# A two-layer decoder on one core: softmax reciprocals transposed ahead of the value products, a logarithm moved between exponentials, and B rows spread one turn sooner

## The diff under test

Four edits, all of order but one. The transpose of the reciprocals is issued in the fourth turn, just ahead of the value products, instead of at the start of the fifth; so that it does not touch the bank that the values of its own sequence go to, its output lies in the other sequence's bank. ScalarE copies the result after the first of the four exponentials of turn five instead of after the fourth. The logarithm of the norm is issued ahead of the fourth exponential of turn eight instead of after it; the exponential that follows it stays where it was. In the state loop TensorE spreads the B row of a state that follows a GpSimd state one turn sooner.

```diff
@@ -206,7 +206,8 @@
         HID, EOUT, LOGITS = [ps[:, 4, :], P], [PT, MS, ps[:, 2, :]], ps[:, 3, :]
         FHID, FOUT = ps[:, 1, :], ps[:, 1, :]
         O = [ps[:, 2, :], ps[:, 3, :]]
-        O_PV, O_R, O_PROJ = ([o[:, i * 128:(i + 1) * 128] for o in O] for i in (0, 1, 3))
+        O_PV, O_PROJ = ([o[:, i * 128:(i + 1) * 128] for o in O] for i in (0, 3))
+        O_R = [o[:, 128:256] for o in (O[1], O[0])]
 
         def tiles(bank):
             return bank.rearrange("p (s d) -> p s d", d=DM)
@@ -472,8 +473,9 @@
                 for j in range(HALVES):
                     skip(j)
                 for n in range(STATE + 2):
-                    if (1 if before is None else len(SPREAD)) <= n + 1 < STATE and n + 1 in DVE_STATES:
-                        spread_bc(g, n + 1)
+                    ahead = n + 1 if n + 1 in DVE_STATES else n + 2
+                    if (1 if before is None else len(SPREAD)) <= n + 1 < STATE and n in DVE_STATES:
+                        spread_bc(g, ahead)
                     for j in range(HALVES):
                         if Y_LAG <= n * HALVES + j < SUMS + Y_LAG:
                             add_y(n * HALVES + j - Y_LAG)
@@ -600,7 +602,7 @@
                 for k in range(NS - 1):
                     scores(k)
                 for k in range(steps + TURN_X - QUADS + 1):
-                    for delay, work in ((TURN_R, transpose_r), (PROJECT_O, out_proj), (TURN_X, transpose_seq)):
+                    for delay, work in ((PROJECT_O, out_proj), (TURN_X, transpose_seq)):
                         i = due(k, delay, chain)
                         if i is not None:
                             work(i)
@@ -613,6 +615,7 @@
                         transposes(k)
                     i = due(k, VALUES, chain)
                     if i is not None:
+                        transpose_r(i)
                         values(i)
                     if following is not None and chain == ["x0"]:
                         for i in CONV_TAPS.get(k - steps, ()):
@@ -844,6 +847,10 @@
                     if k >= NP:
                         after_step(act, chain, g, "t", k - NP)
                     for h_ in range(HQ):
+                        if h_ == HQ - 1 and due(k, SEED, chain) is not None:
+                            log_of(due(k, SEED, chain))
+                        if h_ == 1 and due(k, TURN_R, chain) is not None:
+                            copy_r(due(k, TURN_R, chain))
                         ex = nc.scalar.activation(prob[k % NP][:, h_, 0:keys], S[k % NS][:, h_ * keys:(h_ + 1) * keys], ACT.Exp,
                                                   bias=n_max[k % NP][:, h_:h_ + 1],
                                                   accum_out=p_sum[i % 2][:, q * HQ + h_:q * HQ + h_ + 1])
@@ -853,11 +860,14 @@
                     after_seq(act, chain, g, "rp", i)
                     nc.scalar.copy(r_T[i % 2][:, :], O_R[i % 2]).then_inc(at[chain[i // SG], "rT"], 1)
 
-                def seed(i):
-
+                def log_of(i):
                     l, s = ATTN[chain[i // SG]]["layer"], i % SG
                     act.wait_ge(ln_var[l], g * SG + s + 1)
                     nc.scalar.activation(ln_log[:, s:s + 1], var_eps[:, s:s + 1], ACT.Ln).then_inc(ln_logd[l], 1)
+
+                def seed(i):
+
+                    l, s = ATTN[chain[i // SG]]["layer"], i % SG
                     act.wait_ge(ln_logd[l], g * SG + s + 1)
                     nc.scalar.activation(y0[:, s:s + 1], ln_log[:, s:s + 1], ACT.Exp, scale=-0.5).then_inc(ln_seed[l], 1)
 
@@ -889,10 +899,14 @@
                 for k in range(steps + TURN_X - QUADS + 1):
                     if k < steps:
                         exps(k)
+                    elif due(k, SEED, chain) is not None:
+                        log_of(due(k, SEED, chain))
                     i = to_project(k, chain)
                     if i is not None:
                         take_qkv(i)
-                    for delay, work in ((TURN_R, copy_r), (SEED, seed), (TURN_X, copy_x)):
+                    if k >= steps and due(k, TURN_R, chain) is not None:
+                        copy_r(due(k, TURN_R, chain))
+                    for delay, work in ((SEED, seed), (TURN_X, copy_x)):
                         i = due(k, delay, chain)
                         if i is not None:
                             work(i)
```

## What the kernel has to compute

```
x = layernorm(x + mamba(x))              # 256 channels, 16 states, scan over 128 tokens
x = layernorm(x + attention(x, ctx))     # "x0": 16 heads of 8, 120 context rows
x = layernorm(x + experts(x))            # 8 routed experts (top 2), one shared
x = layernorm(x + self_attention(x) + x) # "s1": 128 keys
x = layernorm(x + attention(x, ctx))     # "x1": 120 context rows
x = layernorm(x + quantised_ffn(x))

# mamba, for each state n and each token t
h[n] = exp(dt[t] * A[n]) * h[n] + dt[t] * x[t] * B[t, n]
y[t] = sum_n h[n] * C[t, n]
# attention, for each head
p = exp(scores - max(scores)); o = (p @ v) / sum(p); out = concat(o) @ w_o
# layernorm
(x - mean) / sqrt(var + eps)
```

## Baseline

| | before |
|---|---|
| median of 3 runs | 896.62 us (895.41 to 898.45) |
| profiled execution | 899.04 us, span 896.7 us |
| PE (TensorE) busy | 775.6 us, 86% |
| DVE (VectorE) busy | 700.8 us, 78% |
| ACT (ScalarE) busy | 525.2 us, 59% |
| POOL (GpSimd) busy | 417.4 us, 47% |
| chain that ended last | PE 47%, DVE 29%, ACT 12%, issue 8%, POOL 3% |

### Profiler output for the unedited kernel

The page is one execution under the profiler, slowest core; times in us unless marked ns, Lnnn a source line. Parts: engine busy times, 40 slices in busy tenths (PEclk is TensorE's granted clock), DMA queues, the critical chain, the costliest instruction groups (busy, mean ns, idle before and its releaser), DMA issues.

```text
span 896.7 us, 14756 instructions
## 1 busy us (share of the span) xinstructions
PE 775.6 (86%) x4374; PEld 419.5 (47%) x4374; DVE 700.8 (78%) x1666; ACT 525.2 (59%) x2216; POOL 417.4 (47%) x295
## 2 busy tenths in 40 slices
PE   5678999999778799999878799999977889799974
PEld 2223565566323355556523355646632346455642
DVE  0788785799989776689999867679988978578871
ACT  2533575699643285499844366579854338339852
POOL 2497513444387441364268551444338743246400
PEclk9698999999999899999999999999999999799995
DMA  5332000002031100000222100000213100000000
GB/s 223 108 86 56 13 1 1 4 1 76 13 100 55 36 1 1 4 1 2 78 59 83 46 13 1 1 4 2 77 35 83 48 12 1 1 1 1 1 2 12
DMA packets 14523, 30.14 MB, mean 34 GB/s; under 512 B 1776, under 2 KB 2160, under 8 KB 14320
## 3 DMA queue, kind: packets, MB, share of 16 engines
q1 hardware_dynamic: 14448, 29.24, 11.0%
HBM read 27.92 MB, written 1.31 MB: 33 GB/s over the span
## 4 chain that ended last, share of the span: by engine, by line
PE 47%; DVE 29%; ACT 12%; issue 8%; POOL 3%; DVEq 0%; POOLq 0%; ACTq 0%
PE ps L542 11%; DVE h L1072 10%; PE ps L553 6%; ACT prob L847 5%; PE ps L566 5%; PE ps L637 4%; PE ps L464 4%; DVE d_bx L1061 3%; POOL hc L1343 3%; PE ps L380 3%; PE ps L663 2%; DVE prob_T L1152 2%; PE ps L434 2%; DVE n_max L1144 2%; DVE res L1275 2%
## 5 line engine op out<-in xcount | busy, mean ns | idle before, releaser
L847 ACT ACTIVATE prob<-ps,n_max 128x120 f32<-128x120 f32 (+1 forms) x768 | 268.9, 390 | 12.2 <-DVE n_max L1144 12.2
L1358 POOL TENSOR_TENSOR k_exp<-k_T,const_w 128x960 f32<-128x960 f32 (+1 forms) x92 | 167.1, 1838 | 175.3 <-ACT k_T L795 67.9
L542 PE MATMUL ps<-k_exp,q_T 128*128 128x480 f32 (+1 forms) x384 | 192.9, 587 | 0.8 <-DVE k_exp L1138 0.6
L1343 POOL TENSOR_TENSOR hc<-h,c_s 128x512 f32<-128x512 f32 x124 | 156.3, 1281 | 63.8 <-DVE h L1072 63.8
L847 ACT ACTIVATION_READ_ACCUMULATOR prob<-ps,n_max 128x1 f32 x768 | 179.6, 234 | 0.0
L464 PE MATMUL ps<-hc,const_w 128*128 128x512 f32 x248 | 137.5, 669 | 38.4 <-POOL hc L1343 37.6
L1144 DVE TENSOR_REDUCE n_max<-ps 128x4 f32<-128x480 f32 (+1 forms) x192 | 127.7, 665 | 40.7 <-PE ps L542 38.3
L1072 DVE TENSOR_TENSOR_SCAN h<-ps,d_bx 128x512 f32<-128x512 f32 x128 | 151.3, 1211 | 0.0
L553 PEld LDWEIGHTS ps<-const_w,prob 128*120 128x120 f32 (+1 forms) x768 | 87.6, 138 | 119.4 <-ACT prob L847 82.9
L767 ACT ACTIVATE ps<-dt,neg_a 128x508 f32<-128x508 f32 x128 | 87.0, 686 | 96.3 <-DVE h L1072 95.6
L1152 DVE COPY prob_T<-ps 120x512 f32<-120x512 f32 (+1 forms) x192 | 130.9, 682 | 11.7 <-PE ps L553 7.8
(11 more groups left out here) (151 smaller groups left out, 1024.6 us busy)
## 6 DMA issues: line engine op xcount, KB each, us to landing
c_s<-bc_rows SPq DMA_DIRECT2D x64, 256.0 KB, 3.2
b_s<-bc_rows SPq DMA_DIRECT2D x16, 256.0 KB, 4.4
rest_w<-rest_w_dram SPq DMA_DIRECT2D x1, 2761.0 KB, 11.2
x_pad<-x_pad_dram SPq DMA_DIRECT2D x4, 262.0 KB, 3.2
x<-x_tok_dram SPq DMA_DIRECT2D x4, 256.0 KB, 2.7
out_dram<-x SPq DMA_DIRECT2D x4, 256.0 KB, 2.0
mamba_w<-mamba_w_dram SPq DMA_DIRECT2D x1, 818.0 KB, 4.5
u<-conv_rep_dram SPq DMA_DIRECT2D x1, 512.0 KB, 5.3
```

Of the source, the lines that this page charges most:

```text
L542: nc.tensor.matmul(S[k % NS][:, 0:HQ * keys], q_T[:, s * LEN:(s + 1) * LEN], k_exp[s % 2][:, q * HQ:(q + 1) * HQ, 0:keys], start=True, sto ...
L847: ex = nc.scalar.activation(prob[k % NP][:, h_, 0:keys], S[k % NS][:, h_ * keys:(h_ + 1) * keys], ACT.Exp, bias=n_max[k % NP][:, h_:h_ + 1 ...
L1343: nc.gpsimd.tensor_tensor(hc[i % (2 * NM)][:, :], h[n % NM][:, j, :], c_s[n % NCS][:, :], ALU.mult).then_inc(m_hc, 1)
L1358: nc.gpsimd.tensor_tensor(*masked_k(s, half, 2, ATTN[a]["keys"]), ALU.mult).then_inc(at[a, "km"], 1)
```

## Timing with the edit

Slower: a run takes 1.5% more time than it did.

| | before | after |
|---|---|---|
| median | 897.3 us (4 runs, 895.41 to 898.45) | 910.69 us (4 runs, 909.35 to 912.71) |
| ratio | 1 | 1.0153, 95% interval 1.0125 to 1.0181 |
| PE busy | 775.6 us | 789.9 us |
| DVE busy | 700.8 us | 709.5 us |
| ACT busy | 525.2 us | 524.9 us |

The account below looks back on a forecast made before the run. The prediction took VectorE, with GpSimd close behind, to bound the state loop and TensorE to bound attention. Its terms, -11 - 7 + 14 = -4 us, gave about 893 us, range 883 to 902 us.

Parts of the forecast that it names:

- 11 us off in the state loop: State loop: B rows spread a turn sooner return about two thirds of VectorE's 16.3 us wait, 11 us off.
- 7 us off at the chain ends of attention: Attention chain ends: earlier transpose, copy and logarithm return some 7 of 13 us that VectorE waits for reciprocals and seed.
- 14 us on in its steady part: Steady attention: TensorE stands about 0.35 us before the transpose ahead of the values, in some 40 of 48 sequences, +14 us.
- My strongest way to the other side: Whole kernel: stall in all 48 sequences +19 us, state loop gains 7, chain ends 5: 903.6 us; slower given 0.24.
- The logarithm's overlap: Steady attention: logarithm ahead of the fourth exponential delays the probabilities' transposes by about its 0.27 us, overlapping the same stall.
- ScalarE's slack: Steady attention: ScalarE's slack does not help TensorE there, so the stall costs its full price of 14 us.

## Review

### Why the prediction was wrong

I forecast 893 us, slightly faster, within 883 to 902; the kernel took 910.69 us, 1.5% slower. The sum had three terms: 11 us off in the state loop, 7 us off at the chain ends of attention, 14 us on in its steady part. The two in attention failed. (A chain is a pipeline of 4 or 8 sequences; at its end few of them are left to fill the engines.)

- **The main cause.** The transpose of the reciprocals waits for `r_tok`, the repeated reciprocals, which VectorE writes 0.4 us after the probabilities that the value products need. Put ahead of the value products, it holds them up on TensorE, the engine that bounds steady attention: in the change it waits for `r_tok` 15.4 us in 33 times, for 48 sequences. Moving the transpose without any change on ScalarE, on top of the early spread, took the kernel from 887.66 to 910.48 us. With the whole change in place but the transpose reading the reciprocals of the sequence before, which are long ready, it took 886.85 us. So the wait, and not the place of the transpose, its bank or ScalarE's new order, is the loss.
- **The step that was sized too small.** I had the stall as a cost: reciprocals ready at 425.77 against values that started at 425.44, 0.35 us in 40 sequences, 14 us. Measured: 22.8 us for moving the transpose. In the steady part the time from the value products of one sequence to those of the next (the period) grew from 7.79 to 8.32 us, 0.53 us, by the move alone. With the early logarithm it is 7.88 us without the move and 8.32 with it, so there the stall adds 0.44. I had left out that the values start only after the transpose. In the change `r_tok` was written 0.25 us after the moment at which the values would have started (428.64 against 427.81 + 0.58), the transpose started 0.05 us later, the values 0.26 us behind that, and 0.12 us came back where the transpose had stood: 0.44 us. Most of the shorter periods at the ends of the chains grew as well, the last two of x1 from 7.20 and 6.21 us to 7.76 and 6.93. Spread over all 48 sequences the cost is 22.8 / 48 = 0.47 us each. My strongest way to the other side had 0.4 us for all 48 and gave 903.6 us, which lay above my own range.
- **The step that failed in kind.** I took 7 us off for the waits near the chain ends, since VectorE had waited 9.0 us for the copied reciprocals and 4.0 us for the seed of the norm's root. Nothing came: with the early transpose, the kernel took 910.48 us with the copy in its old place and 910.35 us with the copy between exponentials, and in the change VectorE waits 9.6 us, also in 8 times, for the value products instead. I had added this gain and the stall as if they were apart, but the stall holds up the value products at the chain ends too: TensorE's longest waits for `r_tok`, 1.6 us, are there. With the transpose reading the reciprocals of the sequence before, and so without the stall, VectorE's wait was 4.6 us. Not much more could have come, as the rows of a chain end in the kernel before show:

```profile
133.29 1.08 PE L566 MATMUL ps<-prob_T,v_pad 120*32 120x128 f32 x32
134.67 0.27 ACT L854 COPY r_T<-ps 128x128 f32<-128x128 f32 x1 [3.67 <-PE ps L573]
135.04 0.29 DVE L1181 TENSOR_TENSOR o_T<-ps,r_T 128x128 f32<-128x128 f32 x1 [1.60 <-ACT r_T L854]
...
136.88 0.15 DVE L1203 TENSOR_SCALAR var_eps<-mv 128x1 f32<-128x1 f32 x1
137.07 0.20 ACT L860 ACTIVATE ln_log<-var_eps 128x1 f32<-128x1 f32 x1 [1.97 <-DVE var_eps L1203]
137.31 0.20 ACT L862 ACTIVATE y<-ln_log 128x1 f32<-128x1 f32 x1
137.54 0.22 DVE L1164 SCALAR_TENSOR_TENSOR ny<-y,var_eps 128x1 f32<-128x1 f32 x1 [0.51 <-ACT y L862]
```

VectorE had stood 1.60 us, but the values ended at 134.37 and the copied reciprocals at 134.94: only 0.57 us of the 1.60 hung on the reciprocals. In the eight places this is 0.56 to 0.71 us, some 4.6 of the 9.0 us. The wait for the seed had nothing to give. ScalarE had been idle for 1.97 us when the variance came at 137.03, and began 0.04 us later; the logarithm and the exponential behind it take the 0.51 us that VectorE waits, and no order on ScalarE makes them earlier. It is 4.0 us in both traces. The early logarithm on top of the early spread took 889.82 us against 887.66 without it, if anything a cost: the period went from 7.79 to 7.88 us.
- **The logarithm's overlap was right, its size was not.** I said that it delays the transposes of the probabilities by about its 0.27 us, within the same stall. In the change's trace the exponential behind it starts 0.09 us after it (427.15 and 427.24), and the period shows the same 0.09 us without the early transpose and nothing with it (8.32 us either way).
- **The state loop came near.** I took 11 us off for B rows spread a turn sooner, two thirds of a wait of 16.3 us; alone, this edit took 9.9 us off (897.57 to 887.66). The wait for the row fell to 6.9 us. As forecast, not all of it came back; that GpSimd is the reason was not tested.
- **ScalarE's slack** was said not to help. That held. A copy between two exponentials cost nothing (910.48 and 910.35 us) while its input came ahead of the value products. With the transpose behind the value products and the copy left between exponentials the kernel took 924.08 us, and ScalarE waited 78.9 us for the copy's input.

The three terms were short by 8.8, 7 and 1.1 us, 16.9 of the 17.7 us between 893 and 910.69. The spread and the moved transpose alone make 897.6 - 9.9 + 22.8 = 910.5 us; the copy's and the logarithm's new places change that by 0.2 us, which is within the spread of the runs.

The Trainium skill says, in "TensorE: Matmul & The Clock Gate", section "Step-by-step: what each phase is for", that matmuls stay in program order and that only weight loads are pulled ahead of matmuls in flight. By that rule ready value products cannot pass a transpose that waits, and the traces agree: `prob_T` was written at 428.21 us, the transpose started at 428.69 and the values at 428.95. The strict order therefore holds for the matmuls and not for the weight loads. The latter is seen in the kernel whose transpose reads the reciprocals of the sequence before, where the transpose's weights (PEld is the weight load) were loaded at 418.14, while the matmuls that had started at 417.76 ran to 418.41:

```profile
417.76 0.41 PEld L555 LDWEIGHTS ps<-const_w,prob 128*120 128x120 f32 x4 [0.77 <-ACT prob L857]
418.14 0.14 PEld L578 LDWEIGHTS ps<-const_w,r_tok 128*128 128x128 f32 x1
418.45 0.81 PEld L568 LDWEIGHTS ps<-prob_T,v_pad 120*32 120x32 f32 x32 [0.17 <-issue]
```

In the change that load waited with its matmul, until 428.69.

### What to carry to other kernels

On the engine that bounds a stage, compare for each instruction that is moved forward when its input is ready with when the input of what it now precedes is ready; a gap of 0.4 us paid in every round of a pipeline made a 1.5% loss here, though the moved work itself was free. A row of waits names only the last to arrive, so before a gain is taken from it, look for who arrives next and by how much, and whether the same change delays that one: of two waits of 13 us together less than 5 could be won, and nothing came. And try edits one at a time: here one that gave 9.9 us was hidden under one that cost 22.8.

### What the runs showed that I had not expected

- Beside the late spread TensorE had a low clock: after 2.41 us of idling for GpSimd, the granted clock was 0.57 of full speed over the next 4 us, and two additions took 2.07 us, where a pair took 1.13 us at 1.00 in the kernel after, in the same window. The addition ahead of the spread was both late and slow, and VectorE's 3.02 us for that B row holds both.
- The steady pipeline is so regular that a period can be read to 0.01 us: 8.32 in three kernels with the early transpose and fresh reciprocals, against 7.87 and 7.88 in the two with the early logarithm and no such wait. Here that separates the effects better than the times of whole executions do, which spread over 2 to 6 us for one kernel.
